# Embedding bags and an MLP on one core: two homes for lent rows, 11 more lent columns, and indices of their own for the half passes

**Profile.** How to read it: one execution, slowest core, us unless ns; L and a number is a source line. 1 busy time by engine, 2 the same in 40 slices (tenths; PEclk the granted TensorE clock), 3 DMA queues, 4 the chain that set the end, 5 groups by cost and what they waited for, 6 DMA issues and landing times.

```text
span 4072.6 us, 60466 instructions
## 1 busy us (share of the span) xinstructions
PE 2162.3 (53%) x10076; PEld 1754.9 (43%) x10076; DVE 836.4 (21%) x1471; ACT 24.4 (1%) x57; POOL 3023.8 (74%) x3210
## 2 busy tenths in 40 slices
PE   0031297513966139651496415954169531697987
PEld 0020186402854128531385304843058421585954
DVE  0011121201212122120221212212122120222332
ACT  0000000000000000000000000000000000000001
POOL 7777777777777777777777777777777777777772
PEclk9965598756987569775698757977579775898988
DMA  2332153431534325343253422435224352446896
GB/s 66 69 70 45 29 146 96 128 80 29 154 92 125 79 45 146 88 138 61 53 146 87 140 53 65 139 89 144 43 78 131 93 147 30 120 134 188 305 361 251
DMA packets 281808, 456.23 MB, mean 112 GB/s; under 512 B 95574, under 2 KB 128998, under 8 KB 281382
## 3 DMA queue, kind: packets, MB, share of 16 engines
q1 hardware_dynamic: 162112, 344.52, 27.5%
q0 software_dynamic: 102528, 105.19, 11.7%
q10 hardware_dynamic: 16742, 2.26, 1.9%
HBM read 451.66 MB, written 0.01 MB: 111 GB/s over the span
## 4 chain that ended last, share of the span: by engine, by line
POOL 48%; issue 20%; SPq 18%; PE 11%; DMA 3%; DVE 1%; POOLq 0%; DVEq 0%; ACT 0%
POOL rows L302 46%; SPq L852 13%; PE sums L683 8%; SPq L279 3%; POOL shared L302 2%; DMA weights<-in_w 1%; SPq L811 1%; PE first_sum L525 1%; PE sums L540 1%; DVE pooled L365 1%; DMA shared<-in_emb_table,idx_b 0%; DMA rows<-in_emb_table,idx_a 0%; DMA rows<-in_emb_table,idx_b 0%; PE first_sum L540 0%; POOLq L325 0%
## 5 line engine op out<-in xcount | busy, mean ns | idle before, releaser
L302 POOL DMA_INDIRECT rows<-in_emb_table,idx_a x1792 | 1690.9, 944 | 553.1 <-issue 545.9
L302 POOL DMA_INDIRECT rows<-in_emb_table,idx_b x1280 | 1207.7, 943 | 390.6 <-issue 387.9
L683 PE MATMUL sums<-hidden,weights 128*128 128x256 f32 (+1 forms) x4160 | 908.6, 379 | 182.9 <-DMA weights<-in_w 181.6
L683 PEld LDWEIGHTS sums<-hidden,weights 128*128 128x128 f32 x4160 | 769.7, 197 | 322.9 <-issue 219.2
L508 PE MATMUL turned<-ident,pooled 128*128 128x128 f32 x195 | 52.7, 365 | 1251.3 <-DVE pooled L365 1224.4
L365 DVE TENSOR_REDUCE pooled<-rows 128x64 f32<-128x512 f32 x360 | 363.5, 1018 | 1417.3 <-DMA rows<-in_emb_table,idx_b 1152.7
L525 PE MATMUL first_sum<-feat,weights 128*128 128x256 f32 (+1 forms) x1664 | 469.0, 449 | 301.1 <-DVE feat L378 221.8
L683 PE MATMUL sums<-feat,weights 128*128 128x256 f32 (+1 forms) x2496 | 541.9, 382 | 127.7 <-DMA weights<-in_w 127.7
L508 PEld LDWEIGHTS turned<-ident,pooled 128*128 128x128 f32 x195 | 28.7, 176 | 1274.7 <-DVE pooled L365 1240.4
L683 PEld LDWEIGHTS sums<-feat,weights 128*128 128x128 f32 x2496 | 471.9, 200 | 196.2 <-issue 132.4
L525 PEld LDWEIGHTS first_sum<-feat,weights 128*128 128x128 f32 x1664 | 377.1, 243 | 374.1 <-issue 120.6
(11 more groups left out here) (49 smaller groups left out, 270.5 us busy)
## 6 DMA issues: line engine op xcount, KB each, us to landing
shared<-in_emb_table ACTq DMA_DIRECT2D x8192, 0.2 KB
shared<-in_emb_table SPq DMA_DIRECT2D x7680, 0.2 KB
weights<-in_w SPq DMA_DIRECT2D x140, 768.0 KB
weights<-in_w SPq DMA_DIRECT2D x70, 1024.0 KB
weights<-in_w SPq DMA_DIRECT2D x80, 896.0 KB
weights<-in_w SPq DMA_DIRECT2D x100, 384.0 KB
rows<-in_emb_table,idx_a POOLq DMA_INDIRECT x1792
weights<-in_w SPq DMA_DIRECT2D x50, 512.0 KB
```

Source lines behind the costliest of these rows:

```text
L302: return pool.indirect_dma_start(out=to[:, at * DIM:(at + 1) * DIM], out_offset=None, in_=table, in_offset=bass.IndirectOffsetOnAxis(ap=id ...
L683: last = nc.tensor.matmul(sums[:, bank, 0:N], block_of(j, k, m), inputs[:, k, 0:N], start=(k == 0), stop=(k == ROWS[i] - 1))
```

**Timings so far.**

| What | Value |
|---|---|
| median of 3 runs | 4073.23 us |
| profiled execution, its own time / its span | 4074.39 us / 4072.6 us |
| GpSimd (POOL) busy | 3023.8 us, 74% of the span, 3210 instructions |
| TensorE (PE) busy | 2162.3 us, 53% |
| VectorE (DVE) busy | 836.4 us, 21% |
| chain that ended last, by engine | POOL 48%, issue 20%, SPq 18%, PE 11%, DMA 3% |
| weights and lent rows (queue q1) | 344.52 MB, 27.5% of 16 DMA engines |
| gathered columns (queue q0) | 105.19 MB, 11.7% |

**Reference program.**

```python
pooled = emb_table[x].sum(axis=2)              # x: (2048, 26, 8), table: (125000, 64)
feat = pooled.reshape(x.shape[0], -1)          # (2048, 1664)
for w1, b1, w2, b2 in blocks:                  # hidden sizes 1024, 1024, 512
    h = jax.nn.relu(feat @ w1 + b1)
    feat = jax.nn.relu(h @ w2 + b2 + feat)
return jax.nn.sigmoid(feat @ lin_w + lin_b)
```

**Modification.**

- There are two homes, one for each unit. In a wide pass, unit 0 has its home at chunk 7 and unit 1 at chunk 12; the narrow pass and the second half pass use home 0, the first half pass uses home 1, all at chunk 12. A home is filled again as soon as its own last chunk is pooled, instead of after the whole pass.
- Lent columns (of SyncE, of ScalarE): a wide pass (4, 4) and (4, 5) instead of twice (4, 4); the half passes (2, 3) and (0, 3) instead of (0, 2) each. The narrow pass keeps (4, 4).
- The indices of both half passes lie in a tile `half_at`, loaded once at the start, instead of in `idx_a` and `idx_b`.
- SyncE sends the weights of a pass between shares 0.2 and 0.75 of its row fetches (before 0 and 0.75), loads the second half of a pass's indices between the two homes, and fetches the first half pass's rows within the narrow pass's stage.
- ScalarE waits for the stored result ahead of the next sigmoid instead of right behind the store.

```diff
-WIDE = Kind(2, 8, (4, 4))
-NARROW = Kind(1, 8, (4, 4))
-HALF = Kind(1, 4, (0, 2))
+WIDE = Kind(2, 8, ((0, 7), (1, 12)), ((4, 4), (4, 5)))      # units, members, homes, lent
+NARROW = Kind(1, 8, ((0, 12),), ((4, 4),))
+HALVES = [Kind(1, 4, ((1, 12),), ((2, 3),)), Kind(1, 4, ((0, 12),), ((0, 3),))]
...
+    def home_freed(p, home, f):
+        def place(kind):
+            return max(n for n, (g, u, h) in enumerate(fills(kind))
+                       if home_of(kind, g, u) == home and (h == f or kind in HALVES))
+        if not isinstance(p, int):
+            return fills_before(p) + (BASE - len(fills(WIDE)) + place(WIDE) + 1)
+        for q in reversed(range(p)):
+            if any(home == used for used, _ in KINDS[q].homes):
+                return BASE + fills_before(q) + place(KINDS[q]) + 1
+        return BASE
...
             def gather(...):
-                    if g == LAST:
-                        pool.wait_ge(fills_pooled, BASE + fills_before(p))
+                    home = home_of(kind, g, u)
+                    if home is not None:
+                        pool.wait_ge(fills_pooled, home_freed(p, home, fields[-1]))
...
             def fetch(p, kind):                                  # ScalarE
-                act.wait_ge(fills_pooled, BASE + fills_before(p))
                 for n, (u, b, j) in enumerate(loads_of(kind, 1)):
+                    home, _ = kind.homes[u]
+                    if (b, j) == (0, 0):
+                        act.wait_ge(fills_pooled, home_freed(p, home, 1))
...
             def finish(p, kind):                                 # ScalarE
+                act.wait_ge(prob_stored, p * 16 + 16)
                 nc.scalar.activation(prob[:, 0:N], total, ACT.Sigmoid,
...
                               prob[:, 0:N]).then_inc(prob_stored, 16)
-                act.wait_ge(prob_stored, p * 16 + 16)
...
+            act.dma_start(half_at[:, :, :], half_idx.rearrange("h p c -> p h c")).then_inc(half_idx_loaded, 16)
...
             def stage(...):                                      # SyncE
-                sp.wait_ge(fills_pooled, BASE + fills_before(p))
+                for step, (q, of, n, (u, b, j)) in enumerate(loads):
+                    home, _ = of.homes[u]
+                    if (b, j) == (0, 0):
+                        if u == 1 and before_it is not None:
+                            load_second_half()
+                        sp.wait_ge(fills_pooled, home_freed(q, home, 0))
...
-                            step = 2 * n + s // (LOADED // 2) + 1
-                            loaded = load_due(min(parts, int(parts * step / (over * steps))))
+                            share = (2 * step + s // (LOADED // 2) + 1) / steps
+                            loaded = load_due(max(loaded, min(parts, int((share - first) / (last - first) * parts))))
...
-                stage(p, WIDE, p + 1, p - 1, 0.75)
-            stage(WIDE_PASSES, NARROW, WIDE_PASSES + 1, WIDE_PASSES - 1, 1)
+                stage(p, WIDE, [(p, WIDE)], p - 1, 0.2, 0.75)
+            stage(PASSES - 3, NARROW, [(PASSES - 3, NARROW), (PASSES - 2, KINDS[-2])], PASSES - 4, 0.4, 0.95)
```

More of the change, by code:

```diff
@@ L5 @@
 from itertools import product
-Kind = namedtuple("Kind", "units members lent")
-WIDE = Kind(2, 8, (4, 4))
-NARROW = Kind(1, 8, (4, 4))
-HALF = Kind(1, 4, (0, 2))
+Kind = namedtuple("Kind", "units members homes lent")
+WIDE = Kind(2, 8, ((0, 7), (1, 12)), ((4, 4), (4, 5)))
+NARROW = Kind(1, 8, ((0, 12),), ((4, 4),))
+HALVES = [Kind(1, 4, ((1, 12),), ((2, 3),)), Kind(1, 4, ((0, 12),), ((0, 3),))]
+HOMES = 2
 LOADED = 32
@@ L25, in passes_of @@
 def passes_of(batch):
-    last = [NARROW, HALF, HALF]
+    last = [NARROW] + HALVES
     wide = batch - sum(samples_of(kind) for kind in last)
@@ L33, in loads_of @@
 def loads_of(kind, f):
-    return list(product(range(kind.units), range(kind.lent[f]), range(QUARTERS)))
+    return [(u, b, j) for u in range(kind.units) for b in range(kind.lent[u][f]) for j in range(QUARTERS)]
 def build_rec(nc, r_x, half_idx, lent_data, table, w1s, b1s, w2s, b2s, lin_w, lin_b, out):
@@ L59, in build_rec @@
     WIDE_PASSES = KINDS.count(WIDE)
-    HALF0 = KINDS.index(HALF)
-    assert KINDS[:WIDE_PASSES] == [WIDE] * WIDE_PASSES and KINDS[HALF0:] == [HALF] * 2
+    HALF0 = KINDS.index(HALVES[0])
+    assert KINDS[:WIDE_PASSES] == [WIDE] * WIDE_PASSES and KINDS[HALF0:] == HALVES
     WSLOTS = 4
@@ L64, in build_rec @@
     IDX_HALF = 7
-    LAST = CHUNKS - 1
     OWN = FIELDS - FPC
     SLOTS = 12
-    LOADS = max(len(loads_of(kind, f)) for kind in KINDS for f in range(FPC))
+    LOADS = [max(len(loads_of(kind, f)) for kind in KINDS) for f in range(FPC)]
     ROW_BYTES = DIM * 4
@@ L111, in fills, with home_of, in_slots @@
         return [(g, u, f) for g in range(CHUNKS) for u in range(kind.units)
-                for f in ((0,) if kind is HALF else range(FPC))]
-    def in_homes(kind):
-        return sum(g == LAST for g, _, _ in fills(kind))
+                for f in ((0,) if kind in HALVES else range(FPC))]
+    def home_of(kind, g, u):
+        home, chunk = kind.homes[u]
+        return home if g == chunk else None
+    def in_slots(kind):
+        return [n for n, (g, u, _) in enumerate(fills(kind)) if home_of(kind, g, u) is None]
     def fills_before(p):
@@ L120, in rows_before, with landed_by, kept, lent @@
     def rows_before(p):
[L121 to L136, removed]
+        return before(p, lambda kind: len(in_slots(kind)) // SLOTS * BAG * 16)
+    def landed_by(p, of, home, f):
+        return before(p + 1, lambda kind: sum(of(kind, u, f) for u in range(kind.units)
+                                              if kind.homes[u][0] == home))
+    def kept(kind, u, f):
+        return kind.members - kind.lent[u][f]
+    def lent(kind, u, f):
+        return kind.lent[u][f]
+    BASE = len(fills(WIDE))
+    def home_freed(p, home, f):
[8 more added lines that the diff above has]
+        return BASE
+    def slot_freed(p, kind, m):
+        if m >= SLOTS:
+            return fills_before(p) + (BASE + in_slots(kind)[m - SLOTS] + 1)
+        kind_before = KINDS[p - 1] if isinstance(p, int) and p else WIDE
+        return fills_before(p) + (BASE - len(fills(kind_before)) + in_slots(kind_before)[m - SLOTS] + 1)
+    HALF_N = samples_of(HALVES[0])
+    HALF_MEMBERS = HALVES[0].members
     GROUPS = P // HALF_N
@@ L197, in build_rec @@
         idx_b = sb("idx_b", [P, WIDE.units, (CHUNKS - IDX_HALF) * FPC * BAG], r_x.dtype)
-        lent_idx = [sb(f"lent_idx_{f}", [LOADS, PASSES * LOADED], r_x.dtype) for f in range(FPC)]
-        lent_at = [sb(f"lent_at_{f}", [LOADS, PASSES * LOADED], r_x.dtype) for f in range(FPC)]
+        half_at = sb("half_at", [P, PASSES - HALF0, FIELDS * HALF_MEMBERS], r_x.dtype)
+        lent_idx = [sb(f"lent_idx_{f}", [LOADS[f], PASSES * LOADED], r_x.dtype) for f in range(FPC)]
+        lent_at = [sb(f"lent_at_{f}", [LOADS[f], PASSES * LOADED], r_x.dtype) for f in range(FPC)]
         rows = sb("rows", [P, SLOTS, BAG * DIM])
-        shared = sb("shared", [P, WIDE.units, FPC, BAG * DIM])
+        shared = sb("shared", [P, HOMES, FPC, BAG * DIM])
         pooled = sb("pooled", [P, CHUNKS, WIDE.units, P])
@@ L240, in build_rec @@
         idx_b_loaded = sem("idx_b_loaded")
+        half_idx_loaded = sem("half_idx_loaded")
         first_lent_loaded = sem("first_lent_loaded")
@@ L244, in build_rec @@
         rows_landed = [sem(f"rows_landed_{s}") for s in range(SLOTS)]
-        pool_landed = [[sem(f"pool_landed_{u}_{f}") for f in range(FPC)] for u in range(WIDE.units)]
-        sp_landed = [[sem(f"sp_landed_{u}_{q}") for q in range(QUARTERS)] for u in range(WIDE.units)]
-        act_landed = [[sem(f"act_landed_{u}_{q}") for q in range(QUARTERS)] for u in range(WIDE.units)]
+        pool_landed = [[sem(f"pool_landed_{h}_{f}") for f in range(FPC)] for h in range(HOMES)]
+        sp_landed = [[sem(f"sp_landed_{h}_{q}") for q in range(QUARTERS)] for h in range(HOMES)]
+        act_landed = [[sem(f"act_landed_{h}_{q}") for q in range(QUARTERS)] for h in range(HOMES)]
         fills_begun = sem("fills_begun")
@@ L283, in rows_at, with lent_home, in_second, logits_at @@
             return vals
-        def lent_home(u, f, b, s):
-            return shared[s:s + 1, u, f, b * DIM:(b + 1) * DIM].bitcast(U8)
+        def lent_home(home, f, b, s):
+            return shared[s:s + 1, home, f, b * DIM:(b + 1) * DIM].bitcast(U8)
+        def in_second(p):
+            return isinstance(p, int) and p == HALF0
+        def logits_at(p, N):
+            first = samples_of(NARROW) if in_second(p) else 0
+            return logits[:, first:first + N]
         def row_of(at):
@@ L304, in column, with gather @@
                     in_offset=bass.IndirectOffsetOnAxis(ap=idx[:, u, col:col + 1], axis=0))
-            def gather(p, kind, homes_before):
+            def gather(p, kind):
                 for n, (g, u, f) in enumerate(fills(kind)):
[L309 to L313, removed]
```

(115 more changed lines are left out.)

40 lines of the change are left out of this document (22 added, 18 removed).

**After the run.** New time over old: 1.0045, so close to no change.

The kernel became slower: 4094.82 us (median of 11 runs, 4080.01 to 4098.46) against 4074.06 us for the kernel before on the same chip (11 runs, 4072.57 to 4075.65), a ratio of 1.0045 with a 95% interval of 1.0037 to 1.0053. The profiled execution took 4089.85 us, its span 4088.0 us. The runs spread over 18 us, where those of before spread over 3.

The account below looks back on a forecast made before the run. GpSimd, gathering table columns one after the other, was taken to bound the kernel to about 4007 us, before a tail of about 62 us; 4073.2 - 13.8 (columns) - 4.2 (index gap) = 4055.2 us, range 4051 to 4062.

Parts of the forecast that it names:

- GpSimd's gain: On GpSimd's path: 11 columns at 1.25 us, 13.8 us, and the 4.2 us wait for half-pass indices go away.
- The tail should keep its length: After GpSimd's last column: about 62 us on TensorE, VectorE and ScalarE to the end, expected unchanged.
- SyncE keeps its 1024 rows and sends the weights in a shorter stretch, which should not delay the products: In SyncE's queue: 1024 rows as before, weights sent in a shorter stretch, no delay to the products expected.
- ScalarE's load: ScalarE's queue: 1152 rows take about 486 us of a 499 us pass; some 200 us of lateness can be absorbed.
- The way to a slower kernel that was named: SyncE's rows late for chunk 7, GpSimd loses some 10 us in each of six passes, 4115 us; slower given 0.05.
- The new place of the wait for a stored result: The wait falls a pass later, when that store is long done; no size given.

**Why the prediction was wrong.**

**The main cause.** TensorE got its weights late in the last passes: from 3490 us to the end it waited 47.8 us for them, before 11.9. SyncE issues rows and weights in the order of the program, and the change put 24 groups of 32 rows in the narrow pass's stage where 16 were, ahead of the weights for that pass's later layers. Those weights started at 3794.2 us instead of 3758.8. The logits of the last wide pass, whose weights stand among these rows, were 25.1 us late, and those of the narrow pass 31.9 us (3897.1 us instead of 3865.2); from 3910 us to the end TensorE waits 16 us in all, so little of that is made up. With only one of the first half pass's two SyncE columns given back to GpSimd, and all else as changed, those waits for weights fell to 5.4 us and the kernel took 4061.43 us, 0.9969 of the kernel before (0.9956 to 0.9981), instead of 1.0045. With both given back it was 3.4 us and 0.997. In two kernels with the same lent columns, in which other weight times or a later start of the rows let SyncE reach those weights at 3841.6 and 3860.6 us, TensorE stood still for 79.9 and 90.9 us for one weight piece, and the ratios were 1.0142 and 1.0212.

**GpSimd's gain: right, and worth nothing here.** The forecast took 11 columns of 1.25 us and a 4.2 us gap off GpSimd, 18.0 us. GpSimd ended at 3991.3 us instead of 4008.6, 17.3 us earlier. But it no longer set the end: the last fill was pooled at 4019.2 us, 28 us after GpSimd's last column. The first half pass had its logits only at 3987.0 us, 3954.1 before the change, so VectorE and TensorE came late to the last one.

**"The tail should keep its length": the step that failed.** It took for granted that GpSimd stays last. From the end of GpSimd's last column to the end of the kernel it took 96.7 us instead of 64.0; these 32.7 us, less the 17.3 that GpSimd gained, are the 15.4 us by which the profiled span grew. The kernel before already had little room: from the narrow pass's logits its two half passes took 207.4 us, and 190.9 after the change, when they no longer waited for GpSimd. So 16.5 us of delay were free, an estimate from these two traces, and the logits came 31.9 us late. The forecast checked the fetchers by what a wide pass has room for and never summed SyncE's queue for the narrow stage, where the rows of two passes, 768 instead of 512, now stood in one line with the same 48 weight parts: 403 us from the first row to the last instead of 244. That stage began 114 us earlier than before and still ended 44 us later.

**"SyncE keeps its 1024 rows and sends the weights in a shorter stretch, which should not delay the products": right up to the last wide pass, wrong behind it.** From 400 to 3490 us TensorE waited 185.9 us for weights, 378.9 before, and the logits of the last wide pass but one came earlier, at 3222.8 us instead of 3266.5. But the rows of a wide pass, the same in number, were slower: 6.8 us for 16 rows between two weight loads instead of 5.6. SyncE's pauses of 41 to 46 us before the ends of the wide passes are gone in the trace after, so it had no slack when the narrow pass's stage came. For the last wide pass's products TensorE waited 12.8 us for weights, where it had waited for none.

**ScalarE's load: sized right, its side effect missed.** 1152 rows were put at 486 us and took 482.6, and ScalarE itself was never late. But with the 17th column back on GpSimd, 8.7 us more work there, the kernel took 0.9984 of the time of the kernel before on its chip (4075.11 us) instead of 1.0045, SyncE passed its last row of the narrow stage at 3752.3 us instead of 3794.2, and TensorE waited 3.1 us for weights. So this column alone also tips the balance: neither it nor the half pass's two is the whole cause. How ScalarE's rows slow SyncE's isn't settled: in the narrow stage 16 rows between weights took 7.5 us after the change and 5.3 with that column back, but 5.3 as well in a kernel with ScalarE's full load and other weight times.

**The way to a slower kernel that was named** (SyncE's rows late for chunk 7, GpSimd out of slots) had the right queue and the wrong victim. GpSimd waited 2.4 us in all for pooled buffers. It was TensorE that waited, for weights. The new place of the wait for a stored result shows in no wait that the profile names for ScalarE.

**What to carry to other kernels.**

Before an engine's work is lent to a queue that also carries something else in order, sum that queue for every stage, the short last ones above all: what counts is not when the lent work is due but what stands behind it. When the engine that sets the end gets faster, look for the next chain in the last passes; here it lay so close that 18 us off GpSimd became 21 us lost, and one lent column fewer turned it into 12 us won. A spread of the times that grows, here from 3 to 18 us, was a sign that another chain sets the end: the three kernels tried in which GpSimd sets it spread over 1.2 to 2.4 us, the four others over 4.1 to 9.2.

**What the runs showed of the hardware.**

With row fetches in flight on SyncE and ScalarE, gathered columns land late. At the end of the last wide pass of the kernel after, GpSimd issued the last column at 3490.9 us and VectorE could pool the fills at 3508.3 and 3511.0; the kernel before, whose fetchers had finished by then, issued its last at 3499.3 and pooled at 3501.6:

```profile
3490.92 0.94 POOL L342 DMA_INDIRECT shared<-in_emb_table,idx_b  x1 [0.30 <-issue]
3508.27 1.01 DVE L411 TENSOR_REDUCE pooled<-shared 128x64 f32<-128x512 f32 x1 [4.37 <-DMA shared<-in_emb_table,idx_b]
3510.97 1.01 DVE L411 TENSOR_REDUCE pooled<-shared 128x64 f32<-128x512 f32 x1 [1.68 <-DMA shared<-in_emb_table,idx_b]
```

```profile
3501.62 1.01 DVE L365 TENSOR_REDUCE pooled<-shared 128x64 f32<-128x512 f32 x1 [4.02 <-DMA shared<-in_emb_table,idx_b]
```

That is 20.0 us from issue to pooling instead of 2.4. The size varies: other kernels in which both queues fetched rows there had from 13.3 to 20.5 us. With SyncE alone kept quiet there, and ScalarE still fetching, the last column was issued at 3491.0 us and pooled at 3493.6: some 17 us of delay went away; in a second kernel in which SyncE happened to issue no rows there, held from 3484 to 3520 us, it was 7.9 us. The delay does not set the time by itself: with one SyncE column of the first half pass given back it was still 20.5 us, and that kernel was faster than the one before.

The Trainium skill's page "DMA: Bandwidth & Descriptors" says under "Issuing engines are not separate DMA queues" that DMAs started by different engines run on the same 16 DMA engines and interleave. The delay above and SyncE's slower rows agree with that; no run here shows that sharing DMA engines is their cause. The same section calls the time to issue a DMA usually small beside the DMA itself. For these rows of 256 bytes the measurement differs: SyncE issued 304 of them in 122.4 us, 0.40 us each with the reads of their addresses, and ScalarE 1152 in 482.6 us, 0.42 us each. The packets of q10, the queue that carries ScalarE's rows, took 2.4% of the span of 16 DMA engines in the kernel after, which is at most some 0.17 us for each of its 9344 rows (an estimate from these lines of the page):

```profile
q10 hardware_dynamic: 19318, 2.67, 2.4%
...
shared<-in_emb_table ACTq DMA_DIRECT2D x9344, 0.2 KB
```
